# Group sums and gathers taken by TensorE in pairs in the edge loops of a graph network

### What is the reference?

```python
for l in range(W_node.shape[0]):          # 3 layers
    h_in = h
    hx = h @ W_node[l]
    ef = relu(edge_attr @ W_e1[l] + b_e1[l]) @ W_e2[l] + b_e2[l]
    xi, xj = hx[dst], hx[src]
    a = sigmoid(relu(concatenate([xi, xj, edge_attr]) @ Wa1[l] + ba1[l]) @ Wa2[l] + ba2[l])
    msg = a * (xj + ef)
    out = layer_norm(segment_sum(msg, dst) + bias[l], ln_g[l], ln_b[l])
    if l < 2: out = relu(out)
    h = out + h_in
```

### What was edited?

Before, the sum of group q - 3 follows each gather q. After, a table says which sums follow gather q: none after 0, 2 and 4, two after 1, 3 and 5, one after 6 (negative numbers are groups of the block before). With z for a sum, the order of a block was `G0 z4' G1 z5' G2 z6' G3 z0 fold' G4 z1 G5 z2 G6 z3`, with a dash for the block before; it becomes `G0 G1 z4' z5' G2 G3 z6' z0 fold' G4 G5 z1 z2 G6 z3`. The places of `fold`, `turn_later` and `tables_later` stay tied to q. The other engines' programs are unchanged.

```diff
@@ attention
     RB, LAG = 7, 3
+    Z_AFTER = [(), (-3, -2), (), (-1, 0), (), (1, 2), (3,)]
     PAIRS = (B + 1) // 2
@@ body of TensorE
                     gather(l, b, r, q, turn)
-                    if q >= LAG:
-                        z(l, b, r, q - LAG)
-                    elif before:
-                        z(*before, 1 - r, Q - LAG + q)
+                    for k in Z_AFTER[q]:
+                        if k >= 0:
+                            z(l, b, r, k)
+                        elif before:
+                            z(*before, 1 - r, Q + k)
                     if q == LAG and before:
                         fold(*before, 1 - r)
```

### Where does the old version spend its time?

One profiled execution on the slowest core, in us unless ns is written; L12 is line 12 of the kernel. 1 busy time (PEld: TensorE's weight loads), 2 busy tenths in 40 slices (PEclk: granted clock), 3 DMA queues, 4 the chain that ended last, 5 costly groups with the idle time before them and its releaser, 6 DMA issues. The chain is left out here.

```text
span 2890.9 us, 85185 instructions
## 1 busy us (share of the span) xinstructions
PE 2420.0 (84%) x31941; PEld 2169.1 (75%) x31942; DVE 2009.9 (70%) x5233; ACT 846.5 (29%) x2461; POOL 591.8 (20%) x1022
## 2 busy tenths in 40 slices
PE   1011888887999999977999999899998999977997
PEld 1011888886999999943899998899997999973443
DVE  6788999998434444352888888788887898973002
ACT  1000788786000000000433333333333333330001
POOL 0377777770000000000011112111111010010000
PEclk7555899999999999998899999999999999998998
DMA  1743666665000000265333334333332333319665
GB/s 52 216 166 111 204 224 222 222 225 188 2 2 2 2 2 2 106 248 253 128 116 134 112 128 176 109 134 110 130 133 82 135 134 134 133 55 404 291 254 202
DMA packets 119592, 410.66 MB, mean 142 GB/s; under 512 B 33180, under 2 KB 58584, under 8 KB 96984
## 3 DMA queue, kind: packets, MB, share of 16 engines
q1 hardware_dynamic: 49266, 314.32, 29.0%
q10 hardware_dynamic: 56806, 92.10, 8.9%
q0 software_dynamic: 13312, 1.30, 0.6%
HBM read 313.86 MB, written 93.79 MB: 141 GB/s over the span
## 5 line engine op out<-in xcount | busy, mean ns | idle before, releaser
L3004 PE MATMUL e_z_ps<-e_weighted_hot,e_edge 128*128 128x128 f32 x3900 | 553.7, 284 | 29.9 <-PE e_edge_ps L2990 14.9
L3207 DVE TENSOR_SCALAR e_weighted_hot<-iota_free,att_dst_loc,e_attention 128x128 f32<-128x128 f32 x1950 | 563.8, 351 | 0.8 <-ACT e_attention L3082 0.7
L2984 PE MATMUL e_edge_ps<-e_node_parts,e_hot_in 128*128 128x128 bf16 (+1 forms) x5850 | 539.2, 220 | 11.2 <-POOLq L3173 10.3
L3004 PEld LDWEIGHTS e_z_ps<-e_weighted_hot,e_edge 128*128 128x128 f32 x3900 | 479.3, 193 | 41.3 <-issue 22.9
L2987 PE MATMUL e_edge_ps<-e_node_parts,e_hot_in 128*128 (+1 forms) x5850 | 489.7, 193 | 0.0
L2123 POOL DMA_INDIRECT bucket_slots<-sent_rec,sent_index x416 | 408.7, 982 | 229.9 <-issue 124.3
L2984 PEld LDWEIGHTS e_edge_ps<-e_node_parts,e_hot_in 128*128 128x128 bf16 x5850 | 395.0, 99 | 21.6 <-POOLq L3173 11.7
L3079 ACT COPY e_edge<-e_edge_ps 128x256 f32<-128x256 f32 (+1 forms) x525 | 187.6, 357 | 716.8 <-DVE e_scored L3194 643.3
L2987 PEld LDWEIGHTS e_edge_ps<-e_node_parts,e_hot_in 128*128 128x128 bf16 x5850 | 356.5, 98 | 0.0
L3194 DVE SCALAR_TENSOR_TENSOR e_scored<-e_edge_ps,att_wa 128x256 f32<-128x256 f32 (+1 forms) x525 | 211.0, 402 | 79.4 <-PE e_edge_ps L2990 70.7
L2499 DVE TENSOR_REDUCE fast_hop_total<-chip_hop_ps 128x320 f32<-128x960 f32 x50 | 57.9, 1157 | 297.9 <-PE chip_hop_ps L2430 297.9
(11 more groups left out here) (347 smaller groups left out, 3621.6 us busy)
## 6 DMA issues: line engine op xcount, KB each, us to landing
e_hot_in<-hot_rows SPq DMA_DIRECT2D x75, 1664.0 KB, 6.5
last_rows<-weight_rows SPq DMA_DIRECT2D x32, 1600.0 KB, 16.1
first_rows<-weight_rows SPq DMA_DIRECT2D x25, 1600.0 KB, 20.2
hot_rows<-build_hot_out ACTq DMA_DIRECT2D x150, 256.0 KB
weight_rows<-build_w_out ACTq DMA_DIRECT2D x150, 256.0 KB
last_early_rows<-weight_rows SPq DMA_DIRECT2D x21, 1600.0 KB, 17.5
send_keys<-key_rows SPq DMA_DIRECT2D x16, 1664.0 KB, 6.8
e_attr_in<-attr_cols SPq DMA_DIRECT2D x75, 224.0 KB, 6.9
```

What stands on the lines that cost most here:

```text
L2984: nc.tensor.matmul(place[:, D:3 * D], hot_at(r, 0, j), of(j if j < B else b, k, slice(D, 3 * D)), start=(t % 2 == 0 and k == 0), stop=Fals ...
L3004: mm = nc.tensor.matmul(z_ps[:, r, 0:P], edge[:, q, t, :], weighted[:, q, t, :], start=(q == 0 and t == 0), stop=(4 * q + t == J - 1))
L3207: ins = nc.vector.tensor_scalar(weighted[:, q, t, :], g.iota_free[:, :], w.dst_loc[:, bass.ds(tile, 1)], att[:, q, t:t + 1], ALU.is_equal, ...
```

### How long did it take before?

| | |
|---|---|
| median of 3 runs | 2892.84 us (2889.46 to 2898.82) |
| profiled execution | 2893.68 us, span 2890.9 us |
| TensorE matmul busy | 2420.0 us (84%) |
| VectorE busy | 2009.9 us (70%) |
| ScalarE busy | 846.5 us (29%) |
| mean granted TensorE clock | 0.917 |
| edge loops (first to last sum) | 1404 to 2594 us |
| 1900 to 2100 us: TensorE, VectorE busy | 193.77 us, 177.70 us of 200 |

### What was expected?

TensorE (97% busy) and VectorE (89%) were taken to alternate as the bound of the edge loops. +18.7 us over 22 periods, about +1 at layer boundaries and -4 in layer 2 gave +15.5 us: 2908 us, between 2886 and 2920.

### Did it help?

Run time went up by 0.91%.

| | before | after |
|---|---|---|
| median of the runs beside each other | 2891.79 us (4) | 2919.12 us (4) |
| ratio of the times, 95% interval | | 1.0091 (1.0065 to 1.0116) |
| profiled execution | 2893.68 us, span 2890.9 us | 2919.22 us, span 2916.1 us |
| edge loops, first sum to last fold | 1189.9 us | 1214.5 us |
| from one h_pair to the next, layers 0 and 1 | 31.30 us | 32.26 us |

The kernel is 0.9% slower: the medians differ by 27.3 us, the spans of the two profiled executions by 25.2. The edge loops account for 24.6 of the 25.2 us. The last two rows are means of the distances of equal instructions in the two timelines, twenty of them in layers 0 and 1. At +0.96 us, 22 periods of layers 0 and 1 make 21.1 us; the layer boundaries hold the other 3.5; layer 2 is unchanged.

A forecast was written before the change was run, and what follows sets the result against it.

The forecast's parts named there:

- The loss of a period: Layers 0 and 1, transpose to next block's fifth gather: one more sum, +0.95 us less two starts of 0.05, some +0.85 us.
- the term -4 us: Layer 2, which has no transposes, keeps its gain from 75 removed starts of 0.05 us: -4 us.
- The layer boundaries: The two boundaries between layers were to add about 1 us.
- The strongest other way: VectorE's wait at the fifth gather hides slack, the period isn't lengthened, 225 starts come off whole: 2882 us; faster had chance 0.2.

### Why was the prediction right, and where a size was off?

**The cause.** The kernel became 0.9% slower (2919.1 against 2891.8 us) because one group sum left its place ahead of the transpose of h_pair, the result of two blocks. (G0 to G6 are the seven gathers of a block; a start is a change of TensorE from bf16 gathers to float32 sums; a period is two blocks.) The time of h_pair is set by VectorE, which works almost without a gap through the 15.7 us before it. The sum used to fill 0.95 us of TensorE's time until then; now TensorE stands idle for 1.34 us instead of 0.39 us, does the sum afterwards, and everything that VectorE needs next comes later. With that sum put back alone the kernel took 2895.1 us and the two-block period fell from 32.26 to 31.39 us (31.30 before the change); with that sum moved alone in the kernel before, the period was 32.21 us and the time 2912.4 us. With the transpose moved behind the next gather and all pairs kept, the wait was gone, the period was 30.96 us and the kernel took 2884.0 us, 0.44% less than the kernel before. So the pairs themselves are no cost of this size; the place of the sum relative to the transpose is.

**The loss of a period: right mechanism, forecast 0.85 us, measured 0.96 us.** The prediction set the moved sum at 0.95 us, took off two removed starts of 0.05 us, and put the whole on TensorE's path from the transpose to the next block's fifth gather. The stretch of VectorE from that gather to h_pair it left as it was. Means over the ten periods of layer 0, in us:

| | before | after | sum put back | only that sum moved | after, G0 and G1 apart |
|---|---|---|---|---|---|
| h_pair to the next fifth gather's score | 15.61 | 16.38 | 15.50 | 16.49 | 16.44 |
| that score to the next h_pair | 15.69 | 15.87 | 15.88 | 15.71 | 15.73 |

Moving the sum alone costs 0.88 us in the first stretch, not 0.95; the two starts give 0.11 us back there, as the column with the sum put back shows; together 0.77 us. Why the moved sum costs 0.07 us less than it takes was not taken apart. The other 0.18 us are a wait that the prediction did not have. Paired, G1 follows G0 directly and waits up to 0.36 us, in every second block, for ScalarE's copy of the block before's last group. In layers 0 and 1 that is the block of the transpose: G2 then comes too late for VectorE, in the very stretch that was taken as fixed. With G0 and G1 apart this stretch is 15.73 us again. That kernel's period of 32.14 us lies 0.84 us above the 31.30 us before, but this is no confirmation of the 0.85: it has only one start fewer on the path, for which the prediction's own count gives 0.90 us. Net of the start that it removes, the pair of G0 and G1 costs 0.12 us a period, 2.6 us over 22 periods.

**What removing the changes of type gives: the size was right, the sum took it as a gain that stays.** 0.05 us for each removed start of a float32 run was read from the rows, 4 us over layer 2. With G0 and G1 apart, four starts are removed in two blocks, and the period of layer 2 was 29.62 us against 29.83 before: 0.05 us each; with only one sum moved, two are removed, and it was 29.72 us. In the change itself six are removed, 0.3 us, and the wait of G1 takes 0.36 us: 29.85 us, no gain. That makes the term -4 us zero. The wait could have been found ahead: it follows from the two buffers of `edge_ps` once one asks what each gather that comes earlier must wait for. The prediction asked this only of the transpose.

In the trace the 0.05 us lie at the first matmul of a float32 run: the second starts 0.165 us after it, where the others follow each other at 0.112 us. In a pair of sums the first matmul of the second sum follows at 0.112 us too, so it is the step from gathers to sums, and not the start of a sum, that costs. The type and the PSUM buffer change together at that step, and no run took them apart. The Trainium skill, "TensorE: Matmul & The Clock Gate", section "Weight-path perf modes — Fast Weight Load (FWL) and DoubleRow", says that the fast weight load is not used for FP32 inputs. This trace agrees as far as it goes: a weight load of 128 columns takes 99 ns in bf16 and 193 ns in float32. That the longer load ahead of the first float32 matmul makes the 0.05 us is argued, not shown.

**The layer boundaries: forecast +1 us, measured about +3.5 us.** That is 24.6 us less 21.1 us in the 22 periods. About half of it cannot be put down to the change. The first block of layer 2, from its first gather to the next block's, took 31.74 us before and 33.46 us after. It took 33.67 us in the kernel with the sum put back, which as a whole was as fast as before, and 32.17 us with G0 and G1 apart. The granted clock in that stretch was 0.84, 0.79, 0.79 and 0.83 in the same order, so the longer blocks are those with the lower clock; what led to what there stays open. At the boundaries TensorE also waits for the last parts of the next layer's table: 12.2 us after, 10.3 before.

**The sum.** Forecast 18.7 + 1 - 4 = 15.5 us. With the measured terms 21.1 + 3.5 + 0 = 24.6 us, all in the edge loops; the medians differ by 27.3 us. The forecast of 2908 us (2886 to 2920) was 11 us too low, and its range held the measured 2919.1 us by 0.9 us: the direction was earned, that the time still fell inside was in part luck.

**The strongest other way** was that the earlier odd gathers would give VectorE the time back. They did reach it earlier, but VectorE's last waits before the long stretch are for even gathers: with the change it waits 0.87 us for G2 and 0.16 us for G4 of the block behind the transpose. As many sums stand ahead of these as before, and the postponed one comes on top, so neither comes earlier.

### What carries over to other kernels?

In a loop where two engines take turns as the bound, look for the fixed places at which one waits for a long chain of the other, here the transpose, and leave the work that fills that wait ahead of it: a reordering that keeps each engine's total may still lose one item of work in every period. If the order is to be changed, move the waiting step along with the filler. For each instruction that comes earlier, ask which buffer it writes and who must have emptied it; six gains of 0.05 us, one for each start removed in two blocks, were eaten by one wait of 0.36 us.

### What did the runs show of the hardware?

Going from the bf16 gathers to the float32 sums costs little here: 0.05 us at the start of a run of float32 matmuls, by the trace and by layer 2, where two blocks with four starts fewer took 29.62 us against 29.83. No more could be read when bf16 follows: from the first of eight float32 matmuls to the next gather it is 0.94 us, and eight at 0.112 us with 0.05 for the start make 0.95. The 225 starts that this change removes are worth at most 11 us of 2892.
